# A transformer layer on 8 cores: filler products beside attention, from the full array to four 32-column tiles

**Profile.** The page is one execution under the profiler, slowest core; times in us unless marked ns, Lnnn a source line. Parts: engine busy times, 40 slices in busy tenths (PEclk is TensorE's granted clock), DMA queues, the critical chain, the costliest instruction groups (busy, mean ns, idle before and its releaser), DMA issues.

```text
span 4640.3 us, 83621 instructions; the slowest of 8 cores (4625.7 to 4640.3 us)
## 1 busy us (share of the span) xinstructions
PE 4362.7 (94%) x30200; PEld 1654.9 (36%) x30720; DVE 2103.0 (45%) x3115; ACT 2685.8 (58%) x3225; POOL 329.8 (7%) x828
## 2 busy tenths in 40 slices
PE   6887899999999999999999999999999999999988
PEld 3322333333333333333333333333333333333334
DVE  3333345454454544445454454544445454544453
ACT  1375756656566565655656566565655757575721
POOL 1000001010010100101000010100001010101010
PEclk9999999999999999999999999999999999999999
DMA  7477954544454453544545454453543343443332
GB/s 173 117 177 192 213 168 144 169 153 164 135 180 162 143 183 122 197 148 152 165 151 171 140 179 162 142 176 122 190 142 133 130 149 129 142 136 136 132 124 103
DMA packets 296400, 712.77 MB, mean 154 GB/s; under 512 B 93568, under 2 KB 142720, under 8 KB 295552
## 3 DMA queue, kind: packets, MB, share of 16 engines
q1 hardware_dynamic: 291360, 679.59, 44.3%
q0 software_dynamic: 4640, 27.79, 3.8%
HBM read 611.33 MB, written 138.41 MB: 162 GB/s over the span
## 4 chain that ended last, share of the span: by engine, by line
PE 84%; DMA 5%; DVE 4%; ACT 3%; issue 3%; SPq 1%; POOL 0%; DVEq 0%; ACTq 0%; POOLq 0%
PE ps L712 29%; PE ps L801 12%; PE ps L858 11%; PE ps L884 10%; PE ps L490 8%; PE ps L668 5%; PE ps L530 4%; PE ps L894 4%; ACT e_t L863 3%; DMA xr<-x 2%; DMA v_d<-vst 1%; DVE dn_t L926 1%; DMA q_d<-kst 1%; DMA xin<-x 1%; PE ps L443 1%
## 5 line engine op out<-in xcount | busy, mean ns | idle before, releaser
L863 ACT ACTIVATE e_t<-ps 128x1024 bf16<-128x1024 f32 x2048 | 1975.5, 1023 | 968.4 <-PE ps L858 966.6
L712 PE MATMUL ps<-ln_t,ring 128*128 128x512 bf16 x5914 | 1368.2, 380 | 63.5 <-DVE th_t L724 29.1
L712 PEld LDWEIGHTS ps<-ln_t,ring 128*128 128x128 bf16 x6144 | 565.0, 98 | 840.5 <-issue 222.2
L801 PE MATMUL ps<-wd_t,h_t 128*128 128x512 bf16 x2967 | 685.1, 380 | 16.3 <-issue 12.0
L858 PE MATMUL ps<-kv_t 64*128 64x512 bf16 x4096 | 639.5, 384 | 59.4 <-ACT e_t L863 54.2
L724 DVE SCALAR_TENSOR_TENSOR th_t<-th_t,ps 128x512 f32<-128x512 f32 x384 | 263.0, 685 | 915.6 <-ACT th_t L721 915.5
L884 PE MATMUL ps<-e_t,kv_t 128*32 128x512 bf16 x8192 | 636.8, 388 | 33.4 <-DVE on_t L912 33.4
L926 DVE RECIPROCAL dn_t<-dn_t 128x128 f32<-128x128 f32 x512 | 447.0, 916 | 5.4 <-DVE dn_t L922 0.5
L721 ACT ACTIVATE th_t<-ps 128x512 f32<-128x512 f32 x384 | 229.3, 597 | 375.2 <-PE ps L712 371.8
L801 PEld LDWEIGHTS ps<-wd_t,h_t 128*128 128x128 bf16 x3072 | 283.1, 98 | 407.8 <-issue 96.6
L894 PE MATMUL ps<-e_t,ones 128*32 128x512 bf16 x4096 | 402.7, 382 | 0.0
(11 more groups left out here) (64 smaller groups left out, 2588.9 us busy)
## 6 DMA issues: line engine op xcount, KB each, us to landing
ring<-wgu_bf SPq DMA_DIRECT2D x384, 512.0 KB, 3.8
kv_t<-k_d SPq DMA_DIRECT2D x128, 512.0 KB, 4.2
kv_t<-v_d SPq DMA_DIRECT2D x128, 512.0 KB, 6.2
xr<-x SPq DMA_DIRECT2D x70, 512.0 KB, 7.7
ring<-wo_bf SPq DMA_DIRECT2D x64, 512.0 KB, 3.5
x_d<-xr SPq DMA_DIRECT2D x64, 512.0 KB, 3.9
xf<-x_d SPq DMA_DIRECT2D x64, 512.0 KB, 6.5
out<-xf SPq DMA_DIRECT2D x64, 512.0 KB, 3.5
```

The costliest lines, as they stand in the source:

```text
L712: tp = q.pe(lambda e, o0=o0, di=di: e.matmul(bank(b), w[:, o0:o0 + 128], ln3_t[:, di * 512:(di + 1) * 512], start=(di == 0), stop=(di == 7 ...
L801: tp = q.pe(lambda e, hc=hc: e.matmul(bank(b), h_t[:, hc * 512 + t4 * 128:hc * 512 + (t4 + 1) * 128], wd_t[:, hc * D + n * 512:hc * D + (n ...
L863: te = q.act(lambda e, j=j, sl=sl: e.activation(e_t[:, sl * 1024:(sl + 1) * 1024], ps[:, 1024 * j:1024 * (j + 1)], AF.Exp, scale=0.125), [ ...
```

**Old kernel.**

- time, three runs: 4639.26, 4658.43, 5353.22 us
- time of the profiled execution: 4641.84 us
- its span, slowest core: 4640.3 us
- spans of the eight cores: 4625.7 to 4640.3 us
- TensorE busy: 4362.7 us (94%)
- ScalarE busy: 2685.8 us (58%)
- VectorE busy: 2103.0 us (45%)
- TensorE in the chain that ended last: 84% of the span
- TensorE clock granted: 0.989 of full

**Reference program.**

```python
x = x + ln(attn(ln(x), Wq, bq, Wk, bk, Wv, bv, Wo, bo))
x = x + ln(ffn(ln(x), w_gate, w_up, w_down))

def attn(x, ...):        # q, k, v = x @ W + b, split in 16 heads
    scores = q @ k.T / sqrt(64)
    return (softmax(scores) @ v) @ Wo + bo
def ffn(x, ...):         # integer weights, times 1/127
    return (silu(x @ wg.T) * (x @ wu.T)) @ wd.T
```

**Patch.** A helper `mm` takes the place of the direct product in the five kinds of filler chunk. While `fill["tiled"]` is set, which is during the 1024 steps, it emits a product as four of 128x32. Each goes to its own 32 partitions of the same bank, with the same moving operand. The wait stands on the first and the signal on the last. Before and after the steps, and for transposes everywhere, the full array is used.

```diff
-    fill = {"banks": [6, 7], "i": 0}
+    fill = {"banks": [6, 7], "i": 0, "tiled": False}
...
+    def mm(b, lhs, rhs, first, end, after=(), sig=False):
+
+        if not fill["tiled"]:
+            return q.pe(lambda e: e.matmul(bank(b), lhs, rhs, start=first, stop=end), after, sig)
+        for c in range(4):
+            tp = q.pe(lambda e, c=c: e.matmul(
+                ps[32 * c:32 * c + 32, 512 * b:512 * (b + 1)], lhs[:, 32 * c:32 * c + 32], rhs,
+                start=first, stop=end), after if c == 0 else (), sig and c == 3)
+        return tp
...
-                tp = q.pe(lambda e, o0=o0, di=di: e.matmul(
-                    bank(b), w[:, o0:o0 + 128], fm[:, di * 512:(di + 1) * 512],
-                    start=(di == 0), stop=(di == 7)),
+                tp = mm(b, w[:, o0:o0 + 128], fm[:, di * 512:(di + 1) * 512], di == 0, di == 7,
                     [unit_ready(key)] + ln1_tok[blk] + bank_free[b] if di == 0 else (),
                     sig=(di == 7))
...
+    fill["tiled"] = True
     qk_step(0)
     for b in range(nblk):
...
     fill["banks"] = [6, 7, 0, 1, 2, 3]
+    fill["tiled"] = False
```

More of the change, by code:

```diff
@@ L529, in go @@
                 d0 = (di % 4) * 512
-                tp = q.pe(lambda e, w=w, d0=d0, di=di: e.matmul(
-                    bank(b), fm[:, di * 512 + t4 * 128:di * 512 + (t4 + 1) * 128],
-                    w[:, d0:d0 + 512], start=(di == 0), stop=(di == 7)),
+                tp = mm(b, fm[:, di * 512 + t4 * 128:di * 512 + (t4 + 1) * 128],
+                    w[:, d0:d0 + 512], di == 0, di == 7,
                     [unit_ready(keys[0]), unit_ready(keys[1])] + ln1_tok[blk] + bank_free[b]
@@ L667, in go @@
                 d0 = (di % 4) * 512
-                tp = q.pe(lambda e, w=w, d0=d0, di=di: e.matmul(
-                    bank(b), attn_t[:, di * 512 + t4 * 128:di * 512 + (t4 + 1) * 128],
-                    w[:, d0:d0 + 512], start=(di == 0), stop=(di == 7)),
+                tp = mm(b, attn_t[:, di * 512 + t4 * 128:di * 512 + (t4 + 1) * 128],
+                    w[:, d0:d0 + 512], di == 0, di == 7,
                     [unit_ready(keys[0]), unit_ready(keys[1])] + attn_tok[blk] + bank_free[b]
@@ L711, in go @@
                 o0 = which * 1024 + di * 128
-                tp = q.pe(lambda e, o0=o0, di=di: e.matmul(
-                    bank(b), w[:, o0:o0 + 128], ln3_t[:, di * 512:(di + 1) * 512],
-                    start=(di == 0), stop=(di == 7)),
+                tp = mm(b, w[:, o0:o0 + 128], ln3_t[:, di * 512:(di + 1) * 512], di == 0, di == 7,
                     [unit_ready(key)] + ln3_tok[blk] + bank_free[b] if di == 0 else (),
@@ L800, in go @@
                 for hc in range(8 * third, 8 * third + 8):
[L801 to L804, removed]
+                    tp = mm(b, h_t[:, hc * 512 + t4 * 128:hc * 512 + (t4 + 1) * 128],
+                        wd_t[:, hc * D + n * 512:hc * D + (n + 1) * 512], hc == 0, hc == NHC - 1,
                         [h_tok[blk]] + [cast_tok[("d", i)] for i in range(12)] + bank_free[b]
```

**Effect.** The kernel now needs 1.7% less time.

The kernel with the change took 4564.75 us at its fastest, the kernel before 4637.1 us on the same chip. The ratio of the two is 0.9833 (95% interval 0.9811 to 0.9856), so 1.7% faster. In the profiled executions the span fell from 4640.3 to 4565.3 us, and all eight cores gained 70 to 79 us each. The granted clock of TensorE is the same (0.989 before, 0.988 on the shown core after).

A forecast was written before the change was run, and what follows sets the result against it. The prediction took the stretch with attention to be bound by TensorE. It summed -105 (division changes saved), +23 (transposes) and +35 (tile rate) to -47 us, from near 4645 to 4600 us, range 4535 to 4720.

The forecast's parts named there:

- the main mechanism: Between denominators and filler in the steps: both get the same division of the array, so TensorE's change there vanishes, saving 105 us.
- The size of one change of division: In a step's scores, denominators and filler: each change of the array's division costs about 0.107 us.
- How many steps: Of the 1024 steps, an estimated 980 hold filler and save 0.107 us each, 105 us.
- What the transposes cost: Around some 108 groups of eight transposes among filler: two added changes each, 23 us back.
- Whether four tiles take longer than one product: Filler beside attention: a set takes 0.222 against 0.216 us; over 11,520 products 69 us if lasting, half taken, 35 us.
- The fourfold rate of instructions: Filler, 64 pairs in a row: rival, sequencer can't hold it, set 0.24 us, 4840 us; slower by over 2% 0.20.

**Why the prediction came out near, and which of its terms were off.**

The prediction said 4600 us, a gain of 47 us from a time before taken as 4645; the kernel with the change took 4564.75 us at its fastest, the kernel before 4637.1, and the ratio is 0.9833. The direction, the main mechanism and the range (4535 to 4720) were right. The gain was forecast too small: 47 us against the 75 by which the span fell. One term of the sum doesn't exist, another was more than twice too large, and a third was left out. Of the 35 us between 4600 and 4564.75, some 8 come from that time before alone.

**Main cause.** The filler products beside attention now have the same division of the array as the denominators ahead of them, so TensorE no longer changes division there. Before, 0.32 us passed from the denominators' start to the filler's, now 0.21 to 0.22; a step with sixteen filler products fell from 4.86 to 4.75 us. Such a change costs 0.107 us. In the trace it shows as a weight load that starts only with its product, where otherwise it starts 0.21 us ahead. That the price is the unhidden time of this load, 0.10 us, is likely by its size and not shown. 920 steps have the place: 98 us. Three experiments bear the cause out. With only the first filler product tiled the cost moved behind that product and the time was that of before (ratio 1.0008). With filler tiles of 64 columns the denominators, of 32, still differ and the time was no better than before (1.0034). With the first half of each chunk of eight products on the full array and the second half tiled, 2040 changes were added beside attention; the steps took 214.3 us more on the slowest core while TensorE's waits fell by 5.6, so 0.108 us for each.

**The size of one change of division: right.** The prediction took 0.107 us from three places of one step; the runs gave 0.107 and 0.108.

**How many steps: 980 assumed, 920 found.** In the others transposes follow the denominators (65) or the next scores do at once (39). 105 us should have been 98.

**What the transposes cost: 23 us assumed, 6 to 9 found.** The prediction charged two new changes for each of 108 groups of eight transposes. A group that stands right behind the denominators, or right ahead of the scores, had its change already, because a transpose on the full array differs from both. New are only the sides where a group touches filler: 43 from filler to transposes and 39 back, 82 x 0.107 = 9 us, and 25 of the latter lie at a wait that hides them (there the distance from transposes to filler even fell, from 1.46 to 1.36 us), which leaves 57 x 0.107 = 6 us. The term should have been counted by neighbours, not by groups.

**Whether four tiles take longer than one product: the failed step.** From eight value tiles in 0.44 us, 0.222 for a set against 0.216, the prediction took 35 us as half of a possible lasting loss. There is none. Sixteen products take 3.56 us in both forms (medians over the steps), and with the tail tiled 768 tiles took 41.62 us against 41.60 for 192 full products. The excess in the value tiles is paid once behind a change and is not a rate: in the records of the kernel before the first set of value tiles lasts 0.226 us to the second, and the second 0.216 to the denominators; of the full-array filler products behind a change, too, the first lasts 0.227 and the second 0.216. The count in this term was too low as well: 11,840 products (47,360 tiles) run beside attention, not 11,520.

**What the prediction left out: waits, 13 us.** TensorE's waits within the steps grew from 150.8 to 163.9 us, most of it (9.5 us) at the first value product of a head pair, which waits for VectorE's copy out of PSUM. The engines that didn't get faster now end later against TensorE. No run isolates this, but the kernel with the 2040 added changes shows the reverse: its steps are longer, and the same wait fell from 33.0 to 26.8 us on core 2.

**The sum, mended.** -98 for the steps, +6 to +9 for transposes, 0 for the rate, +13 for waits: -76 to -79 us. The steps measured -74.6 us, the span -75.0 us; the 1 to 4 us between stay unexplained. The prediction's -47 came from -105, +23 and +35. That it came out near is in part luck: the 7 us too many for the steps and the 13 left out for waits offset some of the 50 us or so charged too much for transposes and rate.

**What to carry to other kernels.**

On a TensorE that is always busy, count the places where consecutive products differ in the array's division, rows or columns, and price each from the trace (0.107 us here). Where narrow products stand next to full ones, the full ones can be written as side-by-side tiles of the same width. Here this cost nothing in rate, with the wait on the first tile and the signal on the last, and TensorE's code grew from 4.21 to 8.75 MB. It pays only where both neighbours then agree: tiling one product of a run moved the cost, and tiles of 64 columns beside tiles of 32 kept it.

**What the runs showed of the hardware that was not expected.**

The price of a change is nearly the same for every pair seen: full to four 32-column tiles and back 0.10 to 0.12 us, full to 64-row tiles and 64-row to 32-column tiles about 0.11, 32-column tiles to two of 64 columns 0.10.

Weight loads for narrow tiles overlap each other. The eight 128x32 loads for the value tiles took 0.12 us together while one alone takes 0.094, all from the same 128 partitions. In the kernel after the change 28,672 of the filler's loads with a mean of 97 ns kept the weight path busy for 770.9 us only:

```profile
L463 PEld LDWEIGHTS ps<-ln_t,ring 128*32 128x32 bf16 x28672 | 770.9, 97 | 805.5 <-issue 41.7
```

The Trainium skill, page "TensorE: Matmul & The Clock Gate", section "Part 3: Packing small matmuls — row/col tiling", says that a weight load overlaps with running products only when its group of rows differs, and also names a background weight buffer as a target for loads that are pulled ahead. Here the measurement goes against the first: loads over all rows start 0.21 us ahead of their products, while others are under way, and only a changed division held them back. The same section puts the starts of side-by-side tiles about 4 ns apart; four denominator tiles that last 0.38 us each are over in 0.39, which agrees.

The fourfold rate of instructions is free over long rows. With the tail tiled too, TensorE took in one each 27 ns over 41 us, with the code queue at 0.8% of the DMA engines' time.
